# One-core adaLN, linear attention and expert-choice MoE block: the shared FFN ahead of its down products, token lists in another order

## The chip, the core and the metric

The kernel runs on one core of a Trainium2 chip. The metric is the device time of one execution in microseconds; each kernel is run several times and the median is compared. A profile is one more execution, taken by the hardware profiler; its span runs from the first to the last instruction.

## The reference, cut to what matters

Two batches of 1024 tokens with 128 features. Everything is float32.

```python
h = layernorm(x) * (1 + ca) + sa
x = x + ga * linear_attention(h)                  # 16 heads, relu features, decay, W_o
h = layernorm(x) * (1 + cb) + sb
scores = softmax(h @ gate_w.T).transpose(0, 2, 1) # (b, 16 experts, 1024)
topk_w, topk_idx = top_k(scores, 128)             # each expert picks its 128 tokens
e = (gelu(x_tok @ Wg.T) * (x_tok @ Wu.T)) @ Wd.T * topk_w   # hidden 256, per expert
out = scatter_add(e, topk_idx)
shared = (gelu(h @ Ws_g.T) * (h @ Ws_u.T)) @ Ws_d.T         # all tokens, hidden 256
x = x + gb * (out + shared)
```

## The kernel before

Tokens are handled in four groups of 512 (GROUPS, each 4 tiles of 128). The instruction streams of the engines are written out by hand, each in its own block, and are tied by semaphores; every engine takes its instructions in the order of the text. There is no planner. TensorE is `pe`, ScalarE `act`, VectorE `dve`, GpSimd `pool`, and `sp` only issues DMAs. In the profile's rows they are PE, ACT, DVE, POOL and SP.

Opening (PE from L932, to about 43 us): three products of ones (L934) and the modulation vector (L939), then for each group transposes of the normalised tokens (`transposes`, L943, row line L952), `query` (L959), `key` (a bias product L965, then L967), `value` (L975), `sum_kv`, `attend`, `turn_attention` and `project`. ACT brings the results of PE out of PSUM, DVE computes layer norm statistics, POOL half of the normalised rows.

Second norm and routing (to about 52 us): the same transposes, logits (`route`, L1041) and in between the first three products of the shared FFN (`shared_in_up`, L1052, w = 0 to 2). DVE and ACT make the softmax (L725 to L740). POOL multiplies the same values again into `score_rows` (L408), which SP writes to DRAM beside the token rows.

Selection (about 53 to 82 us): PE transposes the scores to one row per (batch, expert, quarter) (L1111). DVE takes the 128 largest of each row in 16 rounds of MAX8 (L789) and MATCH_REPLACE8 (L792), merges two rows (`merged`, 7 stages of one max and one min, L802 and L803, then `common`, L807), and finds the smallest score that is still in (L809). Then it counts (L813, L815), and two small products on PE (`ahead_ps`, `net_ps`, L1134 and L1135) turn the counts into starts. Two scans, `place`, `change` and `begun` (L819 to L839) make the tables for the lists. `begun` compares `steps` (one block of plain slots 0 to 127, then eight blocks, one for each row unit) with a start.

Beside this runs the shared FFN. For each group c there are four products of 512 columns (`shared_in_up`, w = 4c to 4c+3), three PSUM banks in turn (`turns`), so that product w waits until ACT has taken product w-3 out (L545 gelu, L547 copy). POOL multiplies the two halves (L416, `hid_s`, two buffers). `shared_down(c)` (L1057) is two products into the accumulator of the group. PE's order is: in_up of group 0, in_up of group 1, down 0, in_up of group 2, down 1, then a wait for 12 rounds of the selection, in_up of group 3, down 2, then the two small products, then down 3. The product for `gb_row` (L1116) comes ahead of w = 3, and ACT copies `gb_row` (L537) ahead of its first gelu.

Lists (about 82 to 91 us): eight list groups k, each four experts of one batch. `pick(k)` is two products of bfloat16 (L1156, L1157) and for batch 1 a third (L1159), into one of three banks. DVE (batch 0, L844) or ACT (batch 1, L552) compares the result into `passed`. `add_passed(k)` (L1173, four small products) sums it into `lists_ps`, on top of `tiles_passed` (L1142). `take_lists(n)` (DVE, L858 and L859) copies the finished lists out, and POOL then starts the indirect gathers of the token rows (L428). DVE's order is passed 0, passed 2, take 0, passed 4, take 1, passed 6, take 2, take 3.

Experts (about 91 us to the end): 32 units (expert, batch). For each, `turn` transposes the gathered rows (L1200), `gate_up` is eight PE instructions (L1206), `down` four (L1219), and 20 of the 32 units are added back by products with a one-hot matrix (`put_back`, L1230), 12 by an indirect DMA of POOL. At the end `moeT` is gated, transposed, and added to `base_sb`.

Of the kernel before, what the change touches and what calls it, by code (L numbers as in the profile page):

```python
# [38 lines left out]
LATE_ROUND = 12  # L39
# [21 lines left out]
def adaln_moe_block(nc, x, early, attn, bk_row, const, iota, select, wexp, out):  # L61
# [8 lines left out]
    with ctx:  # L70
        def sb(name, shape, dt=F32):
            return ctx.enter_context(nc.sbuf_tensor(name, shape, dt))
# [89 lines left out]
        hid_s = sb("hid_s", [P, 2, FT, GN])  # L162
# [8 lines left out]
        base_sb = sb("base_sb", [P, TILES, D])  # L171
        moeT = sb("moeT", [P, GROUPS, GN])
# [8 lines left out]
        def tiled(p, width=P):  # L181
            return p.rearrange("p (t q) -> p t q", q=width)
# [13 lines left out]
        def gate_col(which, b):  # L196
            return gates[:, which, b:b + 1]
# [166 lines left out]
        def _(pool):  # L364
# [3 lines left out]
            pool.memset(minus[:, :], -1.0).then_inc(tables_set, 1)  # L368

# [37 lines left out]
            pool.wait_ge(rtotal_done, 1)  # L407
# [46 lines left out]
        def _(act):  # L454
# [93 lines left out]

# [6 lines left out]
            act.wait_ge(tables_set, 4)  # L555
# [31 lines left out]
            def gate_moe(g):  # L587

                act.wait_ge(acc_done, g + 1)
                act.activation(moeT[:, g, :], acc[g], ACT.Copy, scale=gate_col(1, g // GPB)).then_inc(moe_act, 1)  # L590
# [7 lines left out]
        def _(dve):  # L598
# [199 lines left out]
            for k in range(STAGES):  # L798
# [31 lines left out]
            dve.tensor_scalar(begun[:, 0, :, :], steps, row_start[:, :], None, op0=ALU.is_ge).then_inc(begun_done, 1)  # L830
# [5 lines left out]
            dve.tensor_scalar(begun[:, 1, :, :], steps, place[:, 0, P - 1:P], None, op0=ALU.is_ge).then_inc(begun_done, 1)  # L836
# [3 lines left out]
                .then_inc(place_steps, 1)  # L840

# [68 lines left out]
            def gate_moe(g):  # L910
                dve.wait_ge(acc_done, g + 1)
                dve.tensor_scalar_mul(moeT[:, g, :], acc[g], gate_col(1, g // GPB)).then_inc(moe_dve, 1)
# [17 lines left out]
        def _(pe):  # L930
# [60 lines left out]
            pe.wait_ge(const_in, 16)  # L991
            transposes(0)
            pe.wait_ge(attn_in, 16)
# [60 lines left out]
            def shared_down(c):  # L1054
                pe.wait_ge(shid_done, (c + 1) * FT)
                for f in range(FT):
                    last = pe.matmul(acc[c], wshared[:, (2 * FT + f) * P:(2 * FT + f + 1) * P], hid_s[:, c % 2, f, :],  # L1057
                                     start=f == 0, stop=False, skip_group_check=True)
                last.then_inc(sdown_mm, 1)
# [47 lines left out]
            shared_in_up(2)  # L1107

            pe.wait_ge(score_done, B)
            for j in range(2):  # L1110
# [3 lines left out]
            pe.wait_ge(gbdiag_done, B)  # L1114
            pe.wait_ge(attT_done, GROUPS)
            pe.matmul(gb_ps[:, 0:B * D], ones[:, 0:P], gb_diag[:, :, :].rearrange("p b d -> p (b d)"), start=True, stop=True)\  # L1116
                .then_inc(gb_mm, 1)
# [12 lines left out]


            pe.wait_ge(select_in, 16)
# [3 lines left out]
            shared_down(GROUPS - 1)  # L1136

            def tiles_passed():
                pe.wait_ge(start_steps, 3)
                pe.wait_ge(begun_done, 2)  # L1140
                for j in range(2):
                    pe.matmul(lists_ps, begun[:, j, 0, :], tiles[:, j, :], start=j == 0, stop=False, skip_group_check=True)  # L1142

            def pick(k):

                e, b = k // B * LISTS, k % B
                rows = slice(32 * (b * 2 + e // 8), 32 * (b * 2 + e // 8) + 32)
                at = slice(1 + e % 8, 1 + e % 8 + LISTS)
                if k >= 3:
                    if (k - 3) % B == 0:  # L1150
                        pe.wait_ge(passed_dve, (k - 3) // B + 1)
                    else:
                        pe.wait_ge(passed_act, (k - 3) // B + 1)
                else:
                    pe.wait_ge(shared_done, 2 * FT * GROUPS)
                pe.matmul(tiled(turns[k % 3]), change[rows, 0, :], begun[rows, 0, at, :], start=True, stop=False)  # L1156
                last = pe.matmul(tiled(turns[k % 3]), change[rows, 1, :], begun[rows, 1, at, :], start=False, stop=b == 0)  # L1157
                if b == 1:
                    last = pe.matmul(tiled(turns[k % 3]), minus[rows.start:rows.start + 1, :],  # L1159
                                     steps[rows.start:rows.start + 1, 0:1, :].to_broadcast([1, LISTS, P]), start=False, stop=True)  # L1160
                last.then_inc(pick_mm, 1)
# [15 lines left out]
            pe.wait_ge(tables_set, 4)  # L1177
# [14 lines left out]
            for k in range(4, LIST_GROUPS):  # L1192
                add_passed(k)
# [55 lines left out]
            def token_major(g):  # L1249
                for t in range(GT):  # L1250
                    last = pe.transpose(room[g][:, t * P:(t + 1) * P], moeT[:, g, t * P:(t + 1) * P], ident)
                last.then_inc(moeT_mm, 1)
# [85 lines left out]
```

## Time and profile before

| | |
|---|---|
| three runs, us | 170.79, 170.91, 171.70 (median 170.91) |
| the profiled execution, us | 171.43 |
| its span, us | 169.5 |
| PE busy | 152.5 us, 90% of the span |
| DVE busy | 105.4 us, 62% |
| POOL busy | 78.9 us, 47% |
| ACT busy | 71.3 us, 42% |
| DMA | 17.34 MB, mean 102 GB/s |

Busy shares are means over stages that have different limits. What counts for a change in one stage is the chain that ends last there. Times inside the profile are counted from the start of the span. "PEclk" in a row is the clock that TensorE was granted in that stretch, as a share of 2.4 GHz: 1.00 is 2.4 GHz, 0.50 is 1.2 GHz. It stands at 1.00 for 18 to 52 us and again from 100 us on, with stretches at the lower level between.

### The profile page before, as it was taken

How to read it: one execution, taken by the hardware profiler on the slowest of the kernel's cores; microseconds unless marked ns; L12 is line 12 of the kernel's file. 1: busy time of each engine (PE TensorE's matmuls, PEld its weight loads, DVE VectorE, ACT ScalarE, POOL GpSimd, SP SyncE). 2: the span in 40 equal slices, each digit the busy share in tenths (PEclk: the TensorE clock that was granted, in tenths of full speed). 3: DMA queues.
4: the chain of work that ended last, by engine and by line, in shares of the span. 5: the costliest groups of instructions: out<-in, count | busy, mean ns of one | idle time of the engine just before them, and what ended most of it. 6: DMA issues, size and time to landing. Idle time of an engine off the chain costs nothing.

```text
span 169.5 us, 2691 instructions
## 1 busy us (share of the span) xinstructions
PE 152.5 (90%) x894; PEld 116.2 (69%) x894; DVE 105.4 (62%) x339; ACT 71.3 (42%) x148; POOL 78.9 (47%) x87
## 2 busy tenths in 40 slices
PE   6979999999797499995877899999999999999990
PEld 2649777998473134443224798999989989898870
DVE  3685158589856999999712063745556275466672
ACT  3445423243763744450132344635445455364520
POOL 1362067020321235541067666877787777881000
PEclk9985899999996569998765579999999999999998
DMA  5997000024271200000012226665475567636416
GB/s 170 336 401 273 0 4 0 0 62 124 62 225 33 26 0 2 0 0 0 4 36 53 63 23 164 150 167 133 117 188 146 110 161 149 146 51 142 124 51 196
DMA packets 18576, 17.34 MB, mean 102 GB/s; under 512 B 3458, under 2 KB 15364, under 8 KB 18564
## 3 DMA queue, kind: packets, MB, share of 16 engines
q1 hardware_dynamic: 15812, 14.04, 26.0%
q0 software_dynamic: 2752, 3.15, 11.7%
q8 instruction: 7, 0.11, 0.3%
q14 instruction: 5, 0.04, 0.1%
HBM read 13.12 MB, written 4.06 MB: 101 GB/s over the span
## 4 chain that ended last, share of the span: by engine, by line
PE 72%; DVE 20%; issue 3%; ACT 2%; POOL 1%; DVEq 0%; ACTq 0%
PE psum L1206 19%; PE psum L1230 11%; PE psum L1219 10%; DVE work L792 4%; DVE best L789 4%; PE psum L934 3%; PE psum L967 3%; PE psum L975 3%; PE psum L1200 3%; PE psum L959 2%; DVE merged L802 2%; PE psum L987 2%; PE psum L952 2%; PE psum L1014 2%; PE psum L1057 2%
## 5 line engine op out<-in xcount | busy, mean ns | idle before, releaser
L428 POOL DMA_INDIRECT xe<-xhat_rows,chosen_row x32 | 32.4, 1012 | 18.0 <-issue 8.8
L1206 PE MATMUL psum<-xeT,wring 128*128 128x128 f32 x256 | 36.5, 289 | 0.6 <-ACT xeT L563 0.6
L1206 PEld LDWEIGHTS psum<-xeT,wring 128*128 128x128 f32 x256 | 33.6, 205 | 2.5 <-issue 0.9
L882 DVE TENSOR_TENSOR hid_e<-gelu_e,psum 128x256 f32<-128x256 f32 x32 | 13.4, 420 | 31.1 <-ACT gelu_e L568 30.8
L438 POOL DMA_INDIRECT base_rows<-weighed,chosen_row x12 | 20.1, 1675 | 5.9 <-issue 3.0
L563 ACT ACTIVATE xeT<-psum,mod,scale_b 128x128 f32<-128x128 f32 x32 | 14.6, 456 | 18.8 <-PE psum L1200 18.8
L1219 PE MATMUL psum<-wring,hid_e 128*128 128x128 f32 x128 | 21.0, 287 | 0.0
L1052 PE MATMUL psum<-hT,wshared 128*128 128x512 f32 x32 | 17.3, 680 | 2.4 <-ACT gelu_s L545 2.4
L568 ACT ACTIVATE gelu_e<-psum 128x256 f32<-128x256 f32 x32 | 12.3, 383 | 14.9 <-PE psum L1206 14.9
L1219 PEld LDWEIGHTS psum<-wring,hid_e 128*128 128x128 f32 x128 | 17.4, 197 | 1.3 <-DVE hid_e L882 0.4
L1230 PE MATMUL psum<-back,eo_hi 128*128 128x512 f32 x40 | 17.4, 435 | 0.0
L416 POOL TENSOR_TENSOR hid_s<-gelu_s,up_s 128x512 f32<-128x512 f32 x8 | 10.1, 1266 | 13.0 <-ACT up_s L547 13.0
L1230 PE MATMUL psum<-back,eo_lo 128*128 128x512 f32 x40 | 15.8, 394 | 0.0
L877 DVE TENSOR_SCALAR back<-iota_sb,chosen_at 128x1024 fp32r<-128x1024 f32 x20 | 15.6, 778 | 0.0
L1052 PEld LDWEIGHTS psum<-hT,wshared 128*128 128x128 f32 x32 | 6.6, 217 | 10.2 <-issue 6.0
L379 POOL TENSOR_SCALAR xhat<-xg,minus_mean,rstd 128x128 f32<-128x128 f32 x8 | 3.7, 468 | 16.5 <-DVE minus_mean L614 16.5
L1200 PE MATMUL psum<-const_sb,xe 128*128 128x128 f32 x32 | 9.4, 292 | 0.6 <-ACT xeT L563 0.6
L1057 PE MATMUL psum<-hid_s,wshared 128*128 128x512 f32 x16 | 9.0, 693 | 0.0
L577 ACT ACTIVATE eo_hi<-psum,xe 128x128 fp32r<-128x128 f32 x20 | 7.3, 367 | 3.5 <-PE psum L1219 2.6
L397 POOL TENSOR_TENSOR xg<-x_sb,bo_gated 128x512 f32<-128x512 f32 x4 | 5.1, 1298 | 7.9 <-DVE bo_gated L750 7.9
L1230 PEld LDWEIGHTS psum<-back,eo_lo 128*128 128x128 f32 x40 | 7.6, 190 | 0.8
L1230 PEld LDWEIGHTS psum<-back,eo_hi 128*128 128x128 f32 x40 | 7.6, 190 | 0.8
(159 smaller groups left out, 250.7 us busy)
## 6 DMA issues: line engine op xcount, KB each, us to landing
wring<-in_wexp SPq DMA_DIRECT2D x16, 384.0 KB, 3.5
x_sb<-in_x SPq DMA_DIRECT2D x4, 256.0 KB, 4.5
base_rows<-xg SPq DMA_DIRECT2D x4, 256.0 KB, 3.2
xhat_rows<-xhat SPq DMA_DIRECT2D x4, 256.0 KB, 3.6
base_sb<-base_rows SPq DMA_DIRECT2D x4, 256.0 KB, 3.5
out_y<-x_sb SPq DMA_DIRECT2D x4, 256.0 KB, 2.5
iota_sb<-in_iota SPq DMA_DIRECT2D x1, 512.0 KB, 6.9
xe<-xhat_rows,chosen_row POOLq DMA_INDIRECT x32, 2.7
```

What stands on the lines that cost most here:

```text
L428: pool.indirect_dma_start(out=xe[:, i % XSLOTS, :], out_offset=None, in_=xhat_rows[b], in_offset=bass.IndirectOffsetOnAxis(ap=chosen_row[: ...
L438: pool.indirect_dma_start(out=base_rows[b], out_offset=bass.IndirectOffsetOnAxis(ap=chosen_row[:, e, b:b + 1], axis=0), in_=weighed[:, sca ...
L563: act.activation(xeT[:, i % GSLOTS, :], xeT_ps[:, (i % GSLOTS) * P:(i % GSLOTS + 1) * P], ACT.Identity, scale=scale_b[:, b:b + 1], bias=mo ...
L568: act.activation(gelu_e[:, i % GSLOTS, :, :], tiled(gu_ps[i % 2][:, 0:F]), ACT.Gelu).then_inc(gelu_done, 1)
L877: dve.tensor_scalar(back[:, k % BSLOTS, :], iota_sb[:, :], chosen_at[:, e, b:b + 1], None, op0=ALU.is_equal).then_inc(back_done, 1)
L882: dve.tensor_tensor(hid_e[:, i % GSLOTS, :, :], gelu_e[:, i % GSLOTS, :, :], tiled(gu_ps[i % 2][:, F:2 * F]), op=ALU.mult).then_inc(hid_do ...
L1052: pe.matmul(tiled(turns[w % 3]), wshared[:, j * P:(j + 1) * P], group(hT, c), start=True, stop=True).then_inc(shared_mm, 1)
L1057: last = pe.matmul(acc[c], wshared[:, (2 * FT + f) * P:(2 * FT + f + 1) * P], hid_s[:, c % 2, f, :], start=f == 0, stop=False, skip_group_ ...
L1200: pe.transpose(xeT_ps[:, (i % GSLOTS) * P:(i % GSLOTS + 1) * P], xe[:, i % XSLOTS, 0:D], ident).then_inc(xeT_mm, 1)
L1206: last = pe.matmul(gu_ps[i % 2][:, j * P:(j + 1) * P], wring[:, w_slot(i), j * P:(j + 1) * P], xeT[:, i % GSLOTS, :], start=True, stop=True)
L1219: last = pe.matmul(eo_ps[:, 0:D], hid_e[:, i % GSLOTS, f, :], wring[:, w_slot(i), (2 * FT + f) * P:(2 * FT + f + 1) * P], start=f == 0, st ...
L1230: last = pe.matmul(acc[b * GPB + c], part[:, k % BSLOTS, :], back[:, k % BSLOTS, c * GN:(c + 1) * GN], start=False, stop=ends and part is ...
```

## The change

1. Opening: one product of ones of 512 columns (`keep_busy(warm_ps, 1)`) is issued on PE after `transposes(0)`.
2. Shared FFN: PE issues w = 3, the `gb_row` product, and then w = 4 to 15 in one row; the four down products follow after the last of them and ahead of the two small products. The wait for 12 rounds (LATE_ROUND) is gone. `hid_s` has four buffers, so POOL no longer waits for a down product. ACT copies `gb_row` after the gelus of group 0. Another product of ones, `keep_busy(acc[0], 1)`, stands between w = 2 and the transposes of the scores.
3. POOL computes `score_rows` after DVE's `scores`, where it waited for `rtotal`.
4. Lists: `steps` has the plain block in the fifth place, between two sets of four. DVE compares the first four blocks at first (512 columns) and the other five (640 columns) after `change`. PE picks 0 and 1, then `tiles_passed`, adds 0, and only then picks 2. DVE's order is passed 0, take 0, passed 2, take 1, passed 4, take 2, passed 6, take 3.
5. Memory: `base_sb` and `moeT` use the space of `xhat` and `hT`; a tile `zeros` is set by POOL at the start and read by nothing.

```diff
+        base_sb, moeT = xhat, hT
...
+            pool.memset(zeros[:, :], 0.0).then_inc(tables_set, 1)
...
-            pool.wait_ge(rtotal_done, 1)
+            pool.wait_ge(score_done, B)
...
                     pool.wait_ge(shared_done, 2 * (c * FT + f + 1))
-                    if c >= 2:
-                        pool.wait_ge(sdown_mm, c - 1)
-                    pool.tensor_tensor(hid_s[:, c % 2, f, :], gelu_s[:, c % 2, f, :], up_s[:, c % 2, f, :],
+                    pool.tensor_tensor(hid_s[:, c, f, :], gelu_s[:, c % 2, f, :], up_s[:, c % 2, f, :],
...
-            act.wait_ge(gb_mm, 1)
-            act.activation(gb_row[:, :, :], tiled(gb_ps[:, 0:B * D]), ACT.Copy).then_inc(gbrow_done, 1)
...
+                if c == 0:
+                    act.wait_ge(gb_mm, 1)
+                    act.activation(gb_row[:, :, :], tiled(gb_ps[:, 0:B * D]), ACT.Copy).then_inc(gbrow_done, 1)
...
-            dve.tensor_scalar(begun[:, 0, :, :], steps, row_start[:, :], None, op0=ALU.is_ge).then_inc(begun_done, 1)
+            dve.tensor_scalar(begun[:, 0, 0:LISTS, :], steps[:, 0:LISTS, :], row_start[:, :], None, op0=ALU.is_ge).then_inc(begun_done, 1)
...
-            dve.tensor_scalar(begun[:, 1, :, :], steps, place[:, 0, P - 1:P], None, op0=ALU.is_ge).then_inc(begun_done, 1)
+            dve.tensor_scalar(begun[:, 1, 0:LISTS, :], steps[:, 0:LISTS, :], place[:, 0, P - 1:P], None, op0=ALU.is_ge).then_inc(begun_done, 1)
...
+            dve.tensor_scalar(begun[:, 0, LISTS:, :], steps[:, LISTS:, :], row_start[:, :], None, op0=ALU.is_ge).then_inc(begun_done, 1)
+            dve.tensor_scalar(begun[:, 1, LISTS:, :], steps[:, LISTS:, :], place[:, 0, P - 1:P], None, op0=ALU.is_ge).then_inc(begun_done, 1)
...
             passed_batch_0(0)
+            take_lists(0)
             passed_batch_0(2)
-            take_lists(0)
+            take_lists(1)
             passed_batch_0(4)
-            take_lists(1)
+            take_lists(2)
             passed_batch_0(6)
-            take_lists(2)
             take_lists(3)
...
+            def keep_busy(bank, n, columns=GN):
+
+                for _ in range(n):
+                    pe.matmul(bank[:, 0:columns], ones[:, 0:P], ones[:, 0:columns], start=True, stop=True)
+
             transposes(0)
+            keep_busy(warm_ps, 1)
...
             shared_in_up(2)
+            pe.wait_ge(x1_done, GROUPS)
+            keep_busy(acc[0], 1)
...
-            for w in range(3, 2 * FT):
+            for w in range(3, 2 * FT * GROUPS):
                 shared_in_up(w)
-            for c in range(1, GROUPS):
-                if c == GROUPS - 1:
-                    pe.wait_ge(max_done, LATE_ROUND)
-                for w in range(2 * FT * c, 2 * FT * (c + 1)):
-                    shared_in_up(w)
-                if c == 1:
-                    pe.wait_ge(x1_done, GROUPS)
-                if c == GROUPS - 1:
+                if w == 3:
...
+            for c in range(GROUPS):
+                if c == GROUPS - 2:
                     pe.wait_ge(gbrow_done, 1)
-                shared_down(c - 1)
+                shared_down(c)
...
-            shared_down(GROUPS - 1)
...
-            tiles_passed()
+            pe.wait_ge(begun_done, 2)
             pe.wait_ge(place_steps, 4)
             pick(0)
             pick(1)
+            tiles_passed()
+            add_passed(0)
             pick(2)
-            add_passed(0)
             pick(3)
```

## Rows read from the trace of the kernel before

**Rows 1.** The page's part 4: the chain that ended last, by engine.
```profile
PE 72%; DVE 20%; issue 3%; ACT 2%; POOL 1%; DVEq 0%; ACTq 0%
```

**Rows 2.** Stretches of the opening: busy PE, PEld, DVE, ACT, POOL; PEclk; DMA.
```profile
9.10:10.10 1.00, 0.00 (x1) 0.03 (x1) 0.96 (x6) 0.78 (x1) 1.00 (x3) 1.00 1.04 412
11.10:17.80 6.70, 6.70 (x27) 5.60 (x26) 4.35 (x24) 3.16 (x6) 2.12 (x4) 0.50 0.69 268
```

**Rows 3.** Chain of waits in the opening: start us, us, what.
```profile
15.63 1.71 PE psum L975 x8
...
20.49 0.89 PE psum L975 x8
```

**Rows 4.** VectorE in order of time, the merge: start us, us, instruction.
```profile
70.35 0.29 DVE L797 TENSOR_TENSOR merged<-best,partner 128x128 f32<-128x128 f32 x1
70.67 1.18 DVE L802 TENSOR_TENSOR merged<-merged 128x64 f32<-128x64 f32 x1
...
72.02 0.23 DVE L802 TENSOR_TENSOR merged<-merged 128x64 f32<-128x64 f32 x1
...
74.00 1.29 DVE L802 TENSOR_TENSOR merged<-merged 128x64 f32<-128x64 f32 x1
...
75.79 1.28 DVE L807 TENSOR_TENSOR common<-merged,partner 128x128 f32<-128x128 f32 x1
```

**Rows 5.** GpSimd in order of time, beside the merge (first and last of three).
```profile
70.51 1.26 POOL L416 TENSOR_TENSOR hid_s<-gelu_s,up_s 128x512 f32<-128x512 f32 x1 [0.45 <-ACT up_s L547]
...
75.66 1.26 POOL L416 TENSOR_TENSOR hid_s<-gelu_s,up_s 128x512 f32<-128x512 f32 x1 [0.45 <-ACT up_s L547]
```

**Rows 6.** Single lines: duration ns min/median/max, first and last start us.
```profile
L789 DVE MAX8 best<-work x15: 427/428/429, 55.8 to 69.5; 128x8 f32<-128x256 f32 x15
...
L740 DVE TENSOR_TENSOR scores<-expd,rtotal x2: 369/522/675, 53.0 to 53.3; 128x128 f32<-128x128 f32 x2
```

**Rows 7.** TensorE in order of time, scores and shared FFN.
```profile
54.04 0.69 PE L1111 MATMUL psum<-const_sb,scores 128*128 128x128 f32 x2 [1.25 <-DVE scores L740]
...
57.97 6.68 PE L1052 MATMUL psum<-hT,wshared 128*128 128x512 f32 x10 [2.38 <-ACT gelu_s L545]
...
66.20 3.60 PE L1052 MATMUL psum<-hT,wshared 128*128 128x512 f32 x8
```

**Rows 8.** Stretches, from the shared FFN to the experts.
```profile
58.00:62.20 4.20, 4.20 (x5) 1.81 (x6) 3.89 (x14) 1.90 (x4) 2.53 (x2) 0.50 0.00 2
62.40:76.60 14.20, 14.20 (x34) 6.03 (x32) 13.29 (x43) 6.57 (x11) 7.27 (x6) 1.00 0.00 1
...
78.90:82.70 3.80, 3.80 (x12) 1.40 (x13) 3.04 (x12) 0.00 (x0) 0.00 (x0) 0.56 0.00 0
...
82.90:86.10 3.20, 2.33 (x18) 0.73 (x14) 1.84 (x5) 1.37 (x2) 0.65 (x1) 1.00 0.00 0
86.30:90.90 4.60, 3.65 (x30) 1.38 (x31) 1.06 (x6) 1.37 (x2) 3.38 (x5) 0.50 0.20 50
...
95.20:99.70 4.50, 4.50 (x22) 4.50 (x22) 1.85 (x4) 1.30 (x3) 2.23 (x3) 0.50 0.14 34
```

**Rows 9.** VectorE in order of time, the first table.
```profile
80.08 0.50 DVE L830 TENSOR_SCALAR begun<-select_sb,row_start 128x1152 bf16<-128x1152 bf16 x1
80.49 0.48 DVE L832 SCALAR_TENSOR_TENSOR place<-above_sum,room_for,least_sum 128x256 f32<-128x256 f32 x1
```

**Rows 10.** Chain of waits, the lists up to the first expert.
```profile
82.31 0.54 PE psum L1156 x2
...
84.50 0.22 PE psum L1157
...
87.45 0.43 PE psum L1157
...
89.50 0.69 DVE passed L844
...
91.11 0.33 PE psum L1200
```

More of the change, by code:

```diff
@@ L38 @@
 WARM = 3
-LATE_ROUND = 12
 LN_EPS = 1e-5
@@ L161, in adaln_moe_block @@
         up_s = sb("up_s", [P, 2, FT, GN])
-        hid_s = sb("hid_s", [P, 2, FT, GN])
+        hid_s = sb("hid_s", [P, GROUPS, FT, GN])
         xe = sb("xe", [P, XSLOTS, D + E])
@@ L170, in adaln_moe_block @@
         eo_lo = sb("eo_lo", [P, BSLOTS, D], F32R)
-        base_sb = sb("base_sb", [P, TILES, D])
-        moeT = sb("moeT", [P, GROUPS, GN])
+        zeros = sb("zeros", [P, P])
+        base_sb, moeT = xhat, hT
         def col(t, table, name):
@@ L589, in gate_moe @@
                 act.wait_ge(acc_done, g + 1)
-                act.activation(moeT[:, g, :], acc[g], ACT.Copy, scale=gate_col(1, g // GPB)).then_inc(moe_act, 1)
+                act.activation(group(moeT, g), tiled(acc[g]), ACT.Copy, scale=gate_col(1, g // GPB)).then_inc(moe_act, 1)
             gate_moe(0)
@@ L911, in gate_moe @@
                 dve.wait_ge(acc_done, g + 1)
-                dve.tensor_scalar_mul(moeT[:, g, :], acc[g], gate_col(1, g // GPB)).then_inc(moe_dve, 1)
+                dve.tensor_scalar_mul(group(moeT, g), tiled(acc[g]), gate_col(1, g // GPB)).then_inc(moe_dve, 1)
             gate_moe(1)
@@ L1056, in shared_down @@
                 for f in range(FT):
-                    last = pe.matmul(acc[c], wshared[:, (2 * FT + f) * P:(2 * FT + f + 1) * P], hid_s[:, c % 2, f, :],
+                    last = pe.matmul(acc[c], wshared[:, (2 * FT + f) * P:(2 * FT + f + 1) * P], hid_s[:, c, f, :],
                                      start=f == 0, stop=False, skip_group_check=True)
@@ L1112, in _ @@
             last.then_inc(scoresT_mm, 1)
[L1114 to L1117, printed above, removed]
-            for w in range(3, 2 * FT):
-                shared_in_up(w)
-            for c in range(1, GROUPS):
-                if c == GROUPS - 1:
-                    pe.wait_ge(max_done, LATE_ROUND)
-                for w in range(2 * FT * c, 2 * FT * (c + 1)):
-                    shared_in_up(w)
-                if c == 1:
-                    pe.wait_ge(x1_done, GROUPS)
-                if c == GROUPS - 1:
+            for w in range(3, 2 * FT * GROUPS):
+                shared_in_up(w)
+                if w == 3:
+                    pe.wait_ge(gbdiag_done, B)
+                    pe.wait_ge(attT_done, GROUPS)
+                    pe.matmul(gb_ps[:, 0:B * D], ones[:, 0:P], gb_diag[:, :, :].rearrange("p b d -> p (b d)"), start=True, stop=True)\
+                        .then_inc(gb_mm, 1)
+            for c in range(GROUPS):
+                if c == GROUPS - 2:
                     pe.wait_ge(gbrow_done, 1)
-                shared_down(c - 1)
+                shared_down(c)
+            pe.wait_ge(shared_done, 2 * FT * GROUPS)
             pe.wait_ge(select_in, 16)
@@ L1135, in _ @@
             pe.matmul(net_ps, net, counted[:, 0:1], start=True, stop=True).then_inc(ahead_mm, 1)
-            shared_down(GROUPS - 1)
             def tiles_passed():
-                pe.wait_ge(start_steps, 3)
-                pe.wait_ge(begun_done, 2)
+                pe.wait_ge(begun_done, 4)
                 for j in range(2):
-                    pe.matmul(lists_ps, begun[:, j, 0, :], tiles[:, j, :], start=j == 0, stop=False, skip_group_check=True)
+                    pe.matmul(lists_ps, begun[:, j, LISTS, :], tiles[:, j, :], start=j == 0, stop=False, skip_group_check=True)
             def pick(k):
@@ L1159, in pick @@
                     last = pe.matmul(tiled(turns[k % 3]), minus[rows.start:rows.start + 1, :],
-                                     steps[rows.start:rows.start + 1, 0:1, :].to_broadcast([1, LISTS, P]), start=False, stop=True)
+                                     steps[rows.start:rows.start + 1, LISTS:LISTS + 1, :].to_broadcast([1, LISTS, P]), start=False, stop=True)
                 last.then_inc(pick_mm, 1)
@@ L1192, in _ @@
             for k in range(4, LIST_GROUPS):
-                add_passed(k)
+                    add_passed(k)
             def turn(i):
@@ L1250, in token_major @@
                 for t in range(GT):
-                    last = pe.transpose(room[g][:, t * P:(t + 1) * P], moeT[:, g, t * P:(t + 1) * P], ident)
+                    last = pe.transpose(room[g][:, t * P:(t + 1) * P], moeT[:, g * GT + t, :], ident)
                 last.then_inc(moeT_mm, 1)
@@ L1309 @@
     own = (unit_of % 8)[:, None] == np.arange(8)[None, :]
-    steps = np.concatenate([np.tile(slots, (P, 1)), np.where(own[:, :, None], slots, f32(-1024)).reshape(P, 8 * P)], axis=1)
+    steps = np.where(own[:, :, None], slots, f32(-1024)).reshape(P, 8 * P)
+    steps = np.concatenate([steps[:, :LISTS * P], np.tile(slots, (P, 1)), steps[:, LISTS * P:]], axis=1)
     columns = np.arange(UNITS)
```

6 lines of the change are left out of this document (3 added, 3 removed).

## Prediction

> **What bounds the kernel now.** I read the page's chain first: PE holds 72% of it and DVE 20% [rows 1]. DVE's share lies in one place, so the next view is the chain in order of time. It shows four stages. From 10 us to about 38 us it is an unbroken row of PE instructions; from 55 to 79 us DVE's rounds and merge; from 82 to 91 us the lists, to and fro between PE and DVE; after that PE again to the end. So a saving on PE counts in the opening and in the experts, and in the selection only what DVE waits for counts.
>
> Then the stretches with their granted clock. PE is at the upper level (2.4 GHz) up to 11.1 us, has a pause from 9.1 to 10.1 us, and then works without a gap from 11.1 to 17.8 us at the lower level, 1.2 GHz [rows 2]. The same eight instructions (L975) cost 1.71 us there and 0.89 us later [rows 3]. In the selection the clock is at the lower level until PE has worked from 57.97 to 62.3 us, then upper, with PE busy for the whole of 62.4 to 76.6 us; it falls again near 79.3 us, is back at 82.8, falls at 86.2, and stays low until 99.8 us [rows 7, 8].
>
> Last, DVE's instructions one by one in the merge. A max of 64 columns takes 0.23 us where it is undisturbed, but 1.18 us at 70.67 and 1.29 us at 74.00; `common` takes 1.28 us where a like instruction of 128 columns takes 0.29 us [rows 4]. Each of the three long ones begins within 0.2 us of the start of a POOL product `hid_s` (three of 1.26 us) and ends with it [rows 5]. They are on the chain.
>
> **The change part by part.** Gains are positive.
>
> *Opening.* The added product of ones is two PE instructions of 512 columns. At the upper level one such instruction takes 0.45 us (3.60 us for eight [rows 7]), so the pair takes 0.9 us and lies in the pause of 1.0 us in which PE waits for ACT [rows 2]. By itself it costs nothing; if it ran over, each us would be on the chain. What it can bring is the clock: PE was idle for that 1.0 us just before the clock fell. If the clock stays up, the 6.8 us from 11.1 to 17.9 shrink. Eight of L975 lose 0.82 of 1.71 us, 48% [rows 3]; 48% of 6.8 us is 3.3 us, and I take 3.2, since small fixed parts don't shrink. What is late next are ACT's query and key copies of group 0, whose start hangs on DVE's statistics and not on PE; in the order of time they would still come just ahead of when PE asks, so the gain stays whole. Bounds 0 (the clock falls anyway) and 3.3. I take the upper one, because the pause that is filled was PE's only one before the fall.
>
> *Ones between w = 2 and the score transposes.* PE is idle 1.25 us before the transposes at 54.04 [rows 7], and the clock is at the lower level there. Two instructions of 0.86 us are 1.7 us, so the transposes start 0.3 to 0.45 us late, on the chain. Against it, the second of DVE's `scores` takes 675 ns and the first 369 [rows 6], with POOL's `score_rows` in the same time; delaying that POOL instruction gives 0.3 us, but only if PE is free. Bounds -0.5 and +0.3; I take -0.3, since the clock there is low in the trace. `score_rows` itself, one us later, is needed only by gathers 30 us on.
>
> *Shared FFN in one row.* Before, PE's first product after the transposes waited for ACT's gelu until 57.97 [rows 7], because ACT first waited for the `gb_row` product and then loaded its table. Now ACT goes straight to the gelu, and PE goes on at 54.9. Left are 13 products of 512 columns (0.90 us each at the upper level [rows 7], 1.7 at the lower) and the `gb_row` product. PE is then busy from 51.4 us on with pauses under 0.1 us. The clock rose after 4.3 us of such work (57.97 to 62.3), 3.9 us (78.9 to 82.8) and 6.8 us (11.1 to 17.9) [rows 2, 7, 8], so I expect it up between 55.3 and 58.2 us. The last product then ends at 67 to 68.5 us, ACT's copy 0.9 us and POOL's product 1.26 us [rows 5] later, at 69 to 70.6. DVE's first merge max starts at 70.67 + 0.3 = 71.0. So all three meetings are gone: 0.95 + 1.06 + 0.99 = 3.0 us [rows 4]. Bounds 1.0 and 3.0. What is late next is nothing but DVE itself. The POOL products now lie beside rounds, which I price at nothing: the 15 MAX8 from 55.8 to 69.5 us all take 427 to 429 ns though POOL's products run beside several [rows 6].
>
> The eight down pairs are 8 x 0.9 = 7.2 us, done near 75, ahead of the counts (78.3 - 3.0 + 0.3 = 75.6). Then PE is empty; the two small products may meet the lower clock: -0.1 (0 to -0.3).
>
> *Tables.* `begun` takes 0.41 us from its start to the next instruction, for 1152 columns [rows 9]; 512 columns should take 0.24 by the columns, with 0.1 fixed. Twice 0.17 is +0.35 (0 to 0.5). The later two fit in the 0.9 us in which DVE waits for pick 0.
>
> *Lists.* Before, from pick 0 to the first `turn` took 91.11 - 82.31 = 8.8 us, with the clock up for some 3.4 us of it [rows 8, 10]. It had come up because down pair 3 filled 78.9 to 82.3 us; that work is gone from there. New sum: 20 list products at 0.22 (upper) or 0.43 us (lower) [rows 10], 4.4 or 8.6; `tiles_passed` 0.3; four additions of 0.25, 1.0; behind the last pick ACT's compare, taken as long as DVE's 0.69 us [rows 10], with its waits and the last addition, 1.1. That is 6.8 us at the upper and 11.0 at the lower level: +2.0 or -2.2 us. The new order takes away DVE's blocks, in which PE waited for `chosen_at`, so PE works almost densely and the clock may come up on the way; I take 9.8 us, -1.0, nearer to the lower level because PE comes from a pause.
>
> *First experts.* Before, dense work began at 95.2 us and the clock rose 4.6 us later [rows 8]. I take 6.3 us, toward the longest seen (6.8), so 1.7 us more at half speed: -0.85 (bounds +0.35 from 3.9 us and -1.1).
>
> *Nothing:* the memset of `zeros` lies in POOL's idle start; the shared space of `base_sb` and `moeT` adds no wait; SP's queue keeps its order; gathers start about as early relative to the lists or earlier.
>
> Sum: 3.2 - 0.3 + 3.0 - 0.1 + 0.35 - 1.0 - 0.85 = 4.3 us. The profiled execution took 171.43 us, so it would take 167.1; the median of the runs is 0.5 us lower, hence 166.6.
>
> **Rivals.**
> A. The clock falls at 11.1 us anyway. For it: the pause is filled with one product only, and its neighbours (two-column products, transposes) are light. Against: 62.4 to 76.6 us holds the upper level once PE has no pause [rows 8]. 166.6 + 3.2 = 169.8.
> B. The lists run mostly at the upper level. For it: dense picks. Against: the stretch 86.3 to 90.9 was busy for 3.65 of 4.6 us and stayed low [rows 8]. Lists +2.0 in place of -1.0: 163.6, a little more with earlier gathers.
> C. The shared FFN stays at the lower level to 62 us as before. Then its last product ends near 70.5 us, two POOL products still meet the merge (2.0 us), and the down pairs run past the counts: 166.6 + 2.2 = 168.8.
> D. Slower: the empty PE before the lists leaves the lower clock for the whole of the lists and far into the experts. Lists at 11.0 us take another 1.2 us; each us at the lower level in the experts costs 0.5. It decides from 6 us more of low clock than I count; with 10 us more it is 166.6 + 1.2 + 5.0 = 172.8. Against: experts' dense work raised the clock in 4.6 us.
> The Trainium skill, page "TensorE: Matmul & The Clock Gate", section "What's actually happening", says that the throttled state is the default and activity lifts it; this speaks for D where PE is left empty, and the trace agrees in that the clock fell near 79.3 us after a pause.
>
> **How the numbers follow.** The forecast has 0.45, A 0.17, B 0.18, C 0.14, D 0.06. A measurement of this kernel tells about 0.5% (0.85 us) from no change. The forecast and B are faster; A (169.8) and C are faster in two thirds and more of their spread; D is slower. That gives 0.84 faster, 0.08 same, 0.08 slower. The range 163.2 to 169.9 leaves out D, part of A and the far end of B.
>
> **What would show it.** Clock at 1.00 through 11 to 18 us and `value` of group 1 ended 3.2 us earlier; L802 all at 0.23 us; L807 at 0.29; POOL's last L416 over before the merge; the transposes of the scores right behind the ones. Wrong if the clock row between 11 and 18 us is 0.50, if MATCH_REPLACE8 stretches beside POOL, or if pick 0 to first turn takes over 11 us.

## The result and the profile after

The changed kernel takes 165.74 us (median of four, 163.85 to 166.32) against 171.31 us (median of four, 170.79 to 172.92) for the kernel before: ratio 0.9623, 95% interval 0.9505 to 0.9741. Forecast were 166.6 us and 163.2 to 169.9. The profiled execution took 163.85 us with a span of 162.0 us, 7.5 us less than the span before. It is the fastest of the four and lies 1.9 us under their median, so a part of the 7.5 us belongs to this one execution and not to the change.

The page of the changed kernel, part 2: the granted clock in 40 slices, and part 4, the chain by engine.

```profile
PEclk9999999999999999997555699999999999999997
...
PE 68%; DVE 20%; ACT 4%; issue 3%; DMA 2%; POOL 1%; DVEq 0%; SPq 0%; ACTq 0%
```

The clock is up from the start to the lists; PE's share of the chain is 68% where it was 72% [rows 1].

The same stretches of the changed kernel: length; busy us of PE, PE's weight loads, DVE, ACT, POOL; granted clock; DMA share; GB/s.

```profile
9.10:10.00 0.90, 0.74 (x2) 0.30 (x2) 0.90 (x4) 0.43 (x1) 0.90 (x3) 1.00 1.00 397
11.10:17.80 6.70, 6.70 (x45) 5.27 (x45) 4.61 (x24) 4.59 (x9) 2.15 (x4) 1.00 0.70 274
...
51.00:69.60 18.60, 18.60 (x44) 8.25 (x44) 17.20 (x65) 8.93 (x16) 10.18 (x9) 1.00 0.07 8
...
75.20:83.90 8.70, 8.26 (x53) 2.63 (x54) 3.71 (x12) 2.75 (x4) 4.27 (x5) 0.50 0.10 28
```

From 11.1 to 17.8 us PE now gets through 45 instructions at 1.00, where it was 27 at 0.50 [rows 2]. From 51.0 to 69.6 us it has no pause. In the lists it works at 1.2 GHz for all of the 8.7 us.

The chain of waits of the changed kernel at the places that the prediction priced: start us, us, what.

```profile
17.12 0.89 PE psum L976 x8
...
50.36 0.45 PE psum L1120 x2
...
50.83 0.44 DVE best L788
...
70.49 0.49 DVE above L812 x2
...
75.17 0.61 PE psum L1159 x2
...
84.07 0.33 PE psum L1204
```

These starts against those before give where the 7.5 us came from. The second `value` was at 20.49 us [rows 3]: 3.4 us. The transposes of the scores were at 54.04 [rows 7]: 3.7. The count that follows the merge was at 77.42 us in the trace of before and is now at 70.49: 6.9. The first pick was at 82.31 and the first expert at 91.11 [rows 10]: 7.1 and 7.0. The rest, 0.5 us, came in the experts.

The merge, as single lines of the changed kernel: duration ns min/median/max, first and last start us.

```profile
L801 DVE TENSOR_TENSOR merged<-merged x7: 224/225/228, 66.7 to 69.1; 128x64 f32<-128x64 f32 x7
...
L806 DVE TENSOR_TENSOR common<-merged,partner x1: 293/293/293, 69.8 to 69.8; 128x128 f32<-128x128 f32 x1
...
L739 DVE TENSOR_TENSOR scores<-expd,rtotal x2: 362/368/374, 49.7 to 49.9; 128x128 f32<-128x128 f32 x2
...
L415 POOL TENSOR_TENSOR hid_s<-gelu_s,up_s x8: 1264/1272/1282, 51.5 to 63.5; 128x512 f32<-128x512 f32 x8
```

All seven max instructions take 0.22 us; of before, the two of 1.18 and 1.29 us and `common` with 1.28 us are gone [rows 4]. POOL's last product starts at 63.5 us, ahead of the merge. `scores` lost its 675 ns instance [rows 6] now that `score_rows` comes behind it.

### The profile page after: what moved, and what is told of

Same layout as the page of the kernel before. It is cut to its first block, busy times and chain, and to the rows that moved or that the text cites. A ratio compares the mean times of both kernels' runs of the same rounds, so it can differ in the third digit from the quotient of the medians.

```text
span 162.0 us, 2696 instructions
## 1 busy us (share of the span) xinstructions
PE 147.3 (91%) x898; PEld 112.4 (69%) x898; DVE 102.5 (63%) x341; ACT 71.0 (44%) x148; POOL 80.2 (50%) x88
## 4 chain that ended last, share of the span: by engine, by line
PE 68%; DVE 20%; ACT 4%; issue 3%; DMA 2%; POOL 1%; DVEq 0%; SPq 0%; ACTq 0%
PE psum L1210 19%; PE psum L1234 11%; PE psum L1223 10%; DVE work L791 5%; DVE best L788 4%; PE psum L968 3%; PE psum L1204 3%; PE psum L960 2%; PE psum L988 2%; PE psum L976 2%; DMA early_sb<-in_early 2%; PE psum L1021 2%; PE psum L1041 2%; PE psum L1159 2%; DVE stats L605 1%
## 5 line engine op out<-in xcount | busy, mean ns | idle before, releaser
L437 POOL DMA_INDIRECT base_rows<-weighed,chosen_row x12 | 21.3, 1778 | 5.3 <-DVE weighed L899 2.6
L1059 PE MATMUL psum<-hT,wshared 128*128 128x512 f32 x32 | 14.7, 599 | 0.2 <-ACT gelu_s L541 0.2
L551 ACT ACTIVATE passed<-psum,half_bias 128x512 bf16<-128x512 f32 x4 | 2.8, 688 | 17.5 <-PE psum L1162 17.5
L1059 PEld LDWEIGHTS psum<-hT,wshared 128*128 128x128 f32 x32 | 5.8, 190 | 5.7 <-issue 5.0
L892 DVE SCALAR_TENSOR_TENSOR eo_lo<-psum,xe,eo_hi 128x128 fp32r<-128x128 f32 x20 | 7.0, 351 | 1.7 <-ACT eo_hi L576 1.2
```

The lines of the kernel that those rows point to most:

```text
L437: pool.indirect_dma_start(out=base_rows[b], out_offset=bass.IndirectOffsetOnAxis(ap=chosen_row[:, e, b:b + 1], axis=0), in_=weighed[:, sca ...
L1059: pe.matmul(tiled(turns[w % 3]), wshared[:, j * P:(j + 1) * P], group(hT, c), start=True, stop=True).then_inc(shared_mm, 1)
```

## The experiments

The runs below were timed in three further calls, each on another chip: first those without the opening's product, without the ones ahead of the transposes, with POOL held back and with the pauses filled; then the control, the old lists and the paired kernels; then the product in the kernel before, the old order of the FFN and the two with ones in the experts. Where two kernels come from different calls, the text says so, and a difference of some tenths of a microsecond between them means nothing. The time of one kernel spreads by 1 to 3 us even in one call. In the profiles the stretches at the lower clock fall elsewhere in each execution. So a time is taken from the median and a mechanism from the rows.

**Without the product of ones in the opening.**

```diff
             transposes(0)
-            keep_busy(warm_ps, 1)
             pe.wait_ge(attn_in, 16)
```

> The changed kernel without the product of ones in the opening. Theory: that one product holds TensorE's clock at 2.4 GHz over 11 to 18 us, worth about 3.3 us; without it the profile shows a granted clock of 0.50 there and the time is 168.5 to 169.5 us (165.7 + 3.3, 0.5 either way). Rival: the clock fell in the kernel before by the chance of that execution, and the gain came from elsewhere; then the time stays at 165 to 166.5 us.

Measured: 169.12 us (168.77 to 169.71), 0.9884 of the kernel before (0.9806 to 0.9961); the changed kernel's ratio is 0.9623. That is 3.4 us over the 165.74 us of the changed kernel, which was timed in another call, and 4.3 us over the 164.82 us of the kernel without the ones ahead of the score transposes (below), timed in the same call and at the changed kernel's ratio, for two instructions of 0.43 us each. The opening without it, stretch and chain:

```profile
9.10:18.90 9.80, 9.03 (x29) 6.43 (x29) 6.68 (x36) 3.84 (x7) 3.48 (x7) 0.50 0.71 282
```

```profile
13.49 2.00 PE psum L968 x8
```

The lower clock is back for about 10 us, even longer than the 6.8 us of the kernel before, and the eight key instructions take 2.00 us where they take 1.09 at the upper level. The theory held.

**Only that product, in the kernel before.**

```diff
             transposes(0)
+            pe.matmul(warm_ps, ones[:, 0:P], ones[:, :], start=True, stop=True)
             pe.wait_ge(attn_in, 16)
```

> The kernel before with nothing but the one product of ones in the opening. Theory: the opening is worth its 3.3 us by itself, 167.4 to 168.8 us, less up to 1 us if this execution's clock dips later. Rival: it is worth it only together with the rest (the later stages meet another clock and give some back): 169 to 170.5 us.

Measured: 168.53 us (166.38 to 169.62) against 171.15 us (167.53 to 173.67) of the kernel before in the same call, so 2.6 us between the medians; the time is in the range of the theory. The two spreads overlap: one of the eleven executions of the kernel before took 167.53 us with nothing added. And the profile of this kernel, of an execution of 169.11 us, doesn't show the mechanism. A stretch, TensorE in order of time with the added product (L993), and the second `value` in the chain:

```profile
9.10:10.10 1.00, 1.00 (x4) 0.77 (x4) 0.96 (x6) 0.47 (x2) 0.92 (x4) 0.50 1.05 412
...
9.53 1.92 PE L993 MATMUL psum<-ones 128*128 128x512 f32 x2
...
19.96 0.89 PE psum L975 x8
```

The clock fell near 7.6 us here, before the product was issued, and came back only at 14.7 us. The product ran at the lower level and stood on the chain with 1.71 us. The opening ended 0.5 us earlier than before (19.96 against 20.49 us [rows 3]). Another 1.3 us of this profile's gain lies in the merge, where two instructions are long instead of three. So that the product by itself keeps the opening's clock up in the kernel before is not shown; the median says only that it is some 2.6 us shorter.

In the changed kernel and its variants that have the product, eleven profiles in all, five show no lower clock in the opening, and six show a dip of 3 to 4 us; without the product it is 6.8 us (before) and 10 us (the run above). The second profile of the changed kernel (the control below) has such a dip. It too began ahead of the product.

```profile
8.70:11.50 2.80, 2.80 (x6) 1.20 (x5) 2.53 (x15) 1.07 (x2) 1.52 (x5) 0.50 0.99 375
```

**Without the product of ones ahead of the score transposes.**

```diff
             shared_in_up(2)
-            pe.wait_ge(x1_done, GROUPS)
-            keep_busy(acc[0], 1)
```

> The changed kernel without the product of ones ahead of the transposes of the scores. Theory: the clock falls near 49 us, the two transposes take 0.69 us in place of 0.45, the shared FFN starts at 1.2 GHz, its last POOL products come 2 us or more later and one or two of them meet the merge (1.0 us each): 166.2 to 168 us. Rival: this product does nothing, as the clock would have stayed up anyway once the opening was kept up: 165 to 166.3 us and a granted clock of 1.00 from 49 to 53 us.

Measured: 164.82 us (164.09 to 165.31), ratio 0.9623 (0.9541 to 0.9706), the same as the changed kernel's. The time lies below the ranges of the theory and of its rival. The clock did fall, which the rival excluded, but from 51.1 to 54.7 us, when the shared FFN was already at work:

```profile
51.10:54.70 3.60, 3.51 (x7) 1.99 (x8) 2.64 (x9) 2.21 (x5) 2.08 (x3) 0.54 0.35 36
```

No price came of it: the POOL products still ended before the merge. No gain of this product can be measured. In the profile of the filled kernel below, which has it, the clock was low there, and it stood on the chain with 1.71 us.

```profile
49.79 1.71 PE psum L996 x2
```

**POOL's last three products held until the merge.**

```diff
                     pool.wait_ge(shared_done, 2 * (c * FT + f + 1))
+                    if c * FT + f >= 2 * GROUPS - 3:
+                        pool.wait_ge(merge_steps, 2)
```

> The changed kernel, but GpSimd holds its last three products of the shared FFN until VectorE's merge begins; nothing else differs. Theory: a VectorE instruction with two SBUF inputs and a GpSimd product shut each other out, so each of the three products of 1.27 us holds up one of the max or min instructions by about 1 us; L801, L802 or L806 show three instructions of about 1.2 us, and the time is 2.5 to 3.5 us longer. Rival: the three long instructions of the kernel before had another cause (TensorE or ScalarE at work beside them), and the merge keeps its 0.22 us instructions: within 0.7 us of the changed kernel.

Measured: 168.92 us (167.86 to 169.94), 3.2 us over the changed kernel in another call and 4.1 us over the kernel without the ones ahead of the transposes (164.82 us) in the same one. From the first max to the count behind the merge it takes 6.9 us here and 3.8 us in the changed kernel, so 3.1 us in the rows. VectorE in order of time in this kernel (the last column is the form):

```profile
68.61 0.23 DVE L803 TENSOR_TENSOR merged<-merged 128x64 f32<-128x64 f32 x1
68.75 1.31 DVE L804 TENSOR_TENSOR merged<-merged 128x64 f32<-128x64 f32 x1
70.10 1.19 DVE L803 TENSOR_TENSOR merged<-merged 128x64 f32<-128x64 f32 x1
71.21 1.30 DVE L804 TENSOR_TENSOR merged<-merged 128x64 f32<-128x64 f32 x1
72.55 0.22 DVE L803 TENSOR_TENSOR merged<-merged 128x64 f32<-128x64 f32 x1
```

and its POOL line of the same stretch:

```profile
68.72 3.71 POOL L417 TENSOR_TENSOR hid_s<-gelu_s,up_s 128x512 f32<-128x512 f32 x3 [7.17 <-DVE merged L798]
```

Three products, three long instructions, each about 1.05 us over its 0.22. TensorE and ScalarE are not what held VectorE: TensorE also works beside the merge of the changed kernel, up to 69.6 us, with no long instruction there, and ScalarE had ended its FFN work at 65.4 us here. The Trainium skill, page "SBUF — State Buffer", section "SBUF: two separate sides", says that a VectorE instruction with two SBUF inputs and a GpSimd instruction that reads SBUF get the shared port one after the other, each for its whole length; by that rule each meeting costs up to one product, 1.27 us, and the trace agrees.

**The old order of the shared FFN.** Down pairs between the groups and the wait for 12 rounds; the rest of the change stays, ScalarE's order included.

```diff
             for w in range(3, 2 * FT * GROUPS):
+                if w == 2 * FT * (GROUPS - 1):
+                    pe.wait_ge(max_done, 12)
                 shared_in_up(w)
...
+                if w >= 2 * FT * 2 - 1 and (w + 1) % (2 * FT) == 0:
...
+                    shared_down((w + 1) // (2 * FT) - 2)
+            shared_down(GROUPS - 1)
```

> The changed kernel with the old order of the shared FFN on TensorE (down pairs between the groups, the wait for 12 rounds ahead of group 3, all four down pairs still ahead of the two small products). Theory: GpSimd's last products fall into the merge again, two or three long max or min instructions of about 1.2 us return, and it is 2.0 to 3.2 us slower than the changed kernel (165.3): 167.3 to 168.5 us. Rival: since ScalarE begins 3 us earlier now, the products are over before the merge even in this order, and only the clock differs: 165 to 166.5 us.

Measured: 165.49 us (164.85 to 168.16), against 165.3 for the changed kernel in another call. My theory missed; the rival's range held, though one product still met the merge. POOL's last two products and VectorE's merge in this kernel:

```profile
66.16 1.27 POOL L415 TENSOR_TENSOR hid_s<-gelu_s,up_s 128x512 f32<-128x512 f32 x1 [2.16 <-ACT up_s L543]
67.88 1.26 POOL L415 TENSOR_TENSOR hid_s<-gelu_s,up_s 128x512 f32<-128x512 f32 x1 [0.45 <-ACT up_s L543]
```

```profile
67.78 0.22 DVE L802 TENSOR_TENSOR merged<-merged 128x64 f32<-128x64 f32 x1
68.03 1.19 DVE L801 TENSOR_TENSOR merged<-merged 128x64 f32<-128x64 f32 x1
69.14 0.21 DVE L802 TENSOR_TENSOR merged<-merged 128x64 f32<-128x64 f32 x1
```

One meeting is left of three. Before, the last two products started at 73.94 and 75.66 us; the merge starts 3 us earlier now, and these products 7.8. So two of the three meetings go without the new order of the down pairs in this execution. What stays in this kernel of the edits that bear on the FFN's start is ScalarE's gelu ahead of `gb_row` and the clock. They were not tried apart by a run, but the rows place them. ScalarE before, then here:

```profile
55.62 0.38 ACT L537 ACTIVATE gb_row<-psum 128x256 f32<-128x256 f32 x1 [3.24 <-PE psum L1116]
...
57.31 0.60 ACT L545 ACTIVATE gelu_s<-psum 128x512 f32<-128x512 f32 x1
```

```profile
51.22 0.60 ACT L541 ACTIVATE gelu_s<-psum 128x512 f32<-128x512 f32 x1
```

The first gelu comes 6.1 us earlier, 3.1 us more than the merge does, now that it no longer stands behind the wait for the `gb_row` product. The other 1.7 us of the 7.8 are gained between the first gelu and the last products, where the clock was at 0.50 up to 62.2 us before [rows 8]. The one meeting of 1.0 us doesn't show against the control's 165.3 us, but the calls are different, so the two medians can't exclude it.

**Lists in the old order, tables and all else as changed.**

```diff
             tiles_passed()
+            pick(2)
             add_passed(0)
-            pick(2)
...
             passed_batch_0(0)
+            passed_batch_0(2)
             take_lists(0)
-            passed_batch_0(2)
+            passed_batch_0(4)
             take_lists(1)
-            passed_batch_0(4)
+            passed_batch_0(6)
             take_lists(2)
-            passed_batch_0(6)
             take_lists(3)
```

> The changed kernel with the old order in the lists (pick 2 ahead of the addition 0; VectorE: passed 0, passed 2, take 0, passed 4, take 1, passed 6, take 2, take 3); tables and the rest as changed. Theory: in the old order TensorE waits for the copied list twice behind VectorE's next block, which the new order avoids; at 1.2 GHz the old order takes 10.0 to 11.0 us against 8.9, and the kernel is 0.6 to 1.5 us slower than the control. Rival: at 1.2 GHz TensorE is the bound in either order and they agree within 0.3 us.

The yardstick of this call was the changed kernel itself:

> The changed kernel once more, as the yardstick for the other runs of this call. Expected near 165.2 us (163.8 to 166.3 so far), in the profile the lists (first pick to first transposition of an expert) at 8.7 to 9.0 us if the clock is at 1.2 GHz in them, as in its first profile.

Measured: control 165.3 us (164.7 to 168.02), ratio 0.9638 (0.9586 to 0.9691); old lists 167.02 us (166.32 to 169.65), ratio 0.9752 (0.9695 to 0.981). 1.7 us, a little over the bound of the theory. Both have the clock at 0.50 throughout the lists. TensorE in the old order, where it waits for the copied list:

```profile
82.84 0.63 PE L1160 MATMUL psum<-begun,change 32*128 32x512 bf16 x1
84.48 0.24 PE L1176 MATMUL psum<-one_col,passed 128*128 128x1 bf16 x4 [1.01 <-DVE chosen_at L860]
...
88.29 0.24 PE L1176 MATMUL psum<-one_col,passed 128*128 128x1 bf16 x4 [0.59 <-DVE chosen_at L860]
```

From the first pick to the first transposition it takes 88.86 - 78.12 = 10.7 us, and 86.04 - 77.26 = 8.8 us in the control. The waits are only a part of the 2.0 us. About 1.0 us is lost ahead of them: the new order issues picks 2 and 3 one right behind the other, and they run side by side, while the old one puts addition 0 between them. From there to pick 6 another 1.05 us is lost, which is the wait of 1.01 us. The tail with the wait of 0.59 us costs 0.25 us more, as the control waits there too, and 0.3 us come back ahead of pick 2. The profile of the old order is of its longest execution (169.65 us), but the clock in the lists is the same in both.

**Picks 4 and 5 side by side** (without the ones ahead of the transposes).

```diff
             pick(4)
-            add_passed(2)
             pick(5)
+            add_passed(2)
             add_passed(3)
```

> The changed kernel without the ones ahead of the score transposes, and with picks 4 and 5 issued side by side (the additions 2 and 3 behind both). Theory: picks of the two batches lie in different groups of 32 rows and run at the same time on the array, as picks 0 and 1 of the profile start together; picks 4 and 5, which were apart, then take 0.8 us less at 1.2 GHz: lists 8.0 to 8.3 us, 0.4 to 0.9 us faster than the control of this call. Rival: the shared start is only how the profile models it, the array takes them in turn, and the lists stay at 8.7 to 9.0 us.

Measured: 164.54 us (163.35 to 166.12), ratio 0.9593 (0.953 to 0.9656) against the control's 0.9638. The intervals overlap, so the time alone does not settle it. The rows do, for the lists. TensorE in this kernel, then in the control, at picks 4 and 5:

```profile
80.17 0.82 PE L1158 MATMUL psum<-begun,change 32*128 32x512 bf16 x2
80.57 0.85 PE L1159 MATMUL psum<-begun,change 32*128 32x512 bf16 x2
81.22 0.63 PE L1161 MATMUL psum<-select_sb,minus 1*128 1x512 bf16 x1
81.78 0.26 PE L1175 MATMUL psum<-one_col,passed 128*128 128x1 bf16 x4
```

```profile
80.92 0.60 PE L1159 MATMUL psum<-begun,change 32*128 32x512 bf16 x1
81.32 0.63 PE L1160 MATMUL psum<-begun,change 32*128 32x512 bf16 x1
...
82.08 0.60 PE L1159 MATMUL psum<-begun,change 32*128 32x512 bf16 x1
82.48 0.63 PE L1160 MATMUL psum<-begun,change 32*128 32x512 bf16 x1
82.91 0.63 PE L1162 MATMUL psum<-select_sb,minus 1*128 1x512 bf16 x1
```

Five products take 81.78 - 80.17 = 1.6 us side by side and 83.47 - 80.92 = 2.55 us apart, with one addition in it; the lists take 84.45 - 76.51 = 7.9 us against 8.8. The additions behind them, whose starts are read and not modelled, come earlier by the same amount, so this is no matter of how a product's end is drawn. The Trainium skill, page "TensorE: Matmul & The Clock Gate", section "The mechanism", says that products in different row groups of the array run at the same time; picks of the two batches lie in rows of different groups of 32, and the trace agrees.

**TensorE's pauses filled with ones.**

```diff
             pe.wait_ge(shared_done, 2 * FT * GROUPS)
+            keep_busy(turns[2], 1)
             pe.wait_ge(select_in, 16)
...
             pe.matmul(net_ps, net, counted[:, 0:1], start=True, stop=True).then_inc(ahead_mm, 1)
+            keep_busy(turns[2], 3)
```

> The changed kernel with ones put into TensorE's pauses of the selection: one product behind the down products, three behind the two small products. Theory: the empty pauses cost the clock; filled, it stays at 2.4 GHz into the lists, the lists take 7.2 to 8.2 us in place of 8.9, and the first experts' low stretch (85 to 92 us) is gone or shorter: 161 to 164.5 us. Rival: the lists are bound by the way to and fro between engines, and the clock falls in them anyway, so that the experts begin low as before: 165 to 167 us.

Measured: 164.93 us (163.05 to 166.12), just above the range of the theory and within the changed kernel's spread. Its lists take 83.81 - 76.28 = 7.5 us with the first picks at 2.4 GHz; in the experts it starts at the lower clock as before.

The same with paired picks and without the ones ahead of the transposes:

> As the run before (paired picks, no ones ahead of the score transposes), and ones in TensorE's pauses of the selection (one product behind the down products, three behind the two small ones). Theory: the clock is at 2.4 GHz at the first picks, lists 7.0 to 7.6 us, and the clock falls later in them, so that the experts begin low all the same: 0.3 to 1.3 us faster than the paired kernel. Rival: what the lists gain is lost again because the experts' stretch at 1.2 GHz is longer by as much; within 0.3 us of the paired kernel.

Measured: 163.94 us (162.95 to 165.66), ratio 0.9555 (0.9505 to 0.9605), 0.6 us under the paired kernel, whose interval overlaps with this one, and 1.4 us under the control. Stretches: the first picks, the rest of the lists, the head of the experts.

```profile
76.20:79.20 3.00, 2.51 (x22) 0.99 (x22) 1.99 (x8) 1.17 (x2) 0.17 (x1) 1.00 0.02 5
79.40:83.20 3.80, 3.59 (x30) 1.25 (x29) 1.62 (x4) 1.38 (x3) 2.89 (x4) 0.50 0.16 39
83.30:87.40 4.10, 2.82 (x15) 2.18 (x14) 0.26 (x2) 1.19 (x3) 3.19 (x4) 0.50 0.26 66
87.50:92.40 4.90, 4.90 (x24) 4.90 (x24) 1.85 (x4) 1.44 (x4) 3.59 (x4) 0.50 0.19 47
```

The lists take 7.1 us, as expected. The clock falls in them and stays low to 92.4 us, although TensorE's longest pauses are in 83.3 to 87.4 us. That is the next thing to fill.

**Two products of ones at the head of the experts**, on top of that.

```diff
             turn(0)
+            keep_busy(gu_ps[1], 1)
             for i in range(UNITS):
...
                 if not i:
                     turn(1)
+                    keep_busy(gu_ps[1], 1)
```

> The filled and paired kernel, with one product of ones in each of TensorE's two waits at the head of the experts (behind the first and the second transposition). Theory: the clock rises once TensorE has no pause, so it rises up to 3.4 us earlier in the experts, and each of these us gives 0.5: 0.5 to 1.7 us faster than the filled and paired kernel (163.9), less 0.2 to 0.9 us where the ones at 1.2 GHz last longer than the wait that they fill. Rival: they cost what they bring: 163.5 to 164.5 us.

Measured: 162.42 us (161.18 to 162.94), against 171.15 us of the kernel before in the same call. Stretches of this kernel:

```profile
80.80:83.10 2.30, 2.09 (x22) 0.81 (x21) 0.93 (x3) 1.15 (x2) 1.80 (x2) 0.50 0.25 64
83.40:87.00 3.60, 3.60 (x12) 2.57 (x12) 0.17 (x2) 0.46 (x1) 2.85 (x3) 0.50 0.25 64
87.20:92.00 4.80, 4.80 (x38) 4.22 (x36) 2.61 (x7) 3.13 (x8) 3.80 (x4) 0.99 0.24 61
```

TensorE is busy for the whole of 83.4 to 87.0 us, where it was busy for 2.82 of 4.1, and from 87.1 us the clock is up: 5.4 us earlier. It does 38 instructions in 4.8 us where it did 24 in 4.9. This is the best kernel with a narrow spread. Its median is 1.5 us under the filled and paired kernel (163.94 us) and 2.9 us under the control (165.3 us), both of another call.

**Three more in the lists.** Ones of 256 columns behind `tiles_passed` and ahead of picks 4 and 6.

```diff
             tiles_passed()
+            keep_busy(turns[2], 1, 256)
             add_passed(0)
...
+            pe.wait_ge(passed_act, 1)
+            keep_busy(turns[1], 1, 256)
             pick(4)
...
+            pe.wait_ge(passed_act, 2)
+            keep_busy(turns[0], 1, 256)
             pick(6)
```

> As the run before, and three products of ones of 256 columns in the lists (behind the marks of the plain block, ahead of picks 4 and 6). Theory: with them the clock stays at 2.4 GHz through the lists into the experts; the lists then take 6.5 to 7.5 us in spite of 1.3 us more work, and the low stretch at the head of the experts is gone: 160.5 to 163 us. Rival: the clock falls in the lists all the same, the ones take 0.9 us each there and push the lists to 8.5 us or more: 164.5 to 166 us.

Measured: 162.46 us in the median, but from 159.25 to 165.36: four of eight at 159.3 to 161.3, four at 163.7 to 165.4. Its profile is of one of the slower executions and shows the rival: the clock falls at 80.5 us and the lists take 85.31 - 77.03 = 8.3 us.

```profile
76.70:80.40 3.70, 3.37 (x26) 1.48 (x28) 2.42 (x9) 1.37 (x2) 0.56 (x1) 0.95 0.02 4
80.60:85.30 4.70, 4.49 (x36) 1.72 (x33) 1.62 (x4) 1.37 (x2) 3.48 (x5) 0.50 0.23 49
```

That the faster ones keep the clock up through the lists is likely and not shown, since no profile of one was taken. What decides between them stays open.

## Why the prediction was right, and where its steps were not

The direction, the size (5.6 us measured, 4.3 forecast) and the range held, but not every step did. The steps below are measured in one profile, whose gain is 7.5 us, 3.2 us more than the sum that was forecast for them; the median is nearer to the forecast than that execution is. Its steps, against the starts in the chain:

- Opening, +3.2: measured 3.4 in the profile, and 3.4 to 4.3 by taking the product away. In the changed kernel the mechanism is shown. The ground for taking the upper bound, that the filled pause was TensorE's only one before the fall, was too strong: in the control the clock fell at 8.2 us, ahead of the product. A dip of 3 to 4 us remained, and the second `value` began at 18.14 us, a gain of 2.4 us. That the profiled execution had no dip was in part luck. Rival A, with no gain at all, falls.
- Ones ahead of the transposes, -0.3: in the profile +0.3 at the start of the transposes and +0.6 at the first MAX8, since the clock was up there and `scores` was 0.3 us shorter; without the product the time is the same. The step leaned on the place of the clock's fall in one execution, and that place moves.
- Three meetings gone, +3.0: the merge gave 3.0 us, and holding three products back cost 3.2. The size is right. The cause within the change was put in part in the wrong place: I gave it to the products in one row, and with the old order of the down pairs two of the three meetings are still gone.
- Tables and small products, +0.25 together: 0.2. The two new `begun` of 512 columns take 0.33 and 0.34 us for 0.50 and 0.51.
- Lists, -1.0, from bounds of 6.8 and 11.0 us: measured 8.9 us, at the lower clock all through. I took the clock as partly up; it was not. And the lower-clock bound was too long by 2.1 us, because I added up 20 products one by one: most picks of the two batches run in pairs. This term was mis-sized; the two errors ran against each other. The new order is worth 1.7 us over the old at that clock, half of it because picks 2 and 3 become a pair, which the prediction had not seen.
- First experts, -0.85: +0.5 in this profile. I took a late rise of 6.3 us after dense work began; it was 3.7.
- Rival B's clock did not come by itself. With the pauses filled it is up for the first picks, and the lists take 7.1 us. Rival D fell: the empty pauses do leave the lists at 1.2 GHz, but filling them brought 0.8 us in the lists and 0.6 us in the median, not six.
- Rival C did not come: the clock was up from 51.0 to 69.6 us.

## What to carry to other kernels

Read the granted clock beside the chain, and look for a single pause ahead of a long stretch at the lower level: one product that nobody reads, put into a wait that exists anyway, was worth 3.4 to 4.3 us in the opening of the changed kernel and, across two calls, about 1.5 us for two of them at the head of the experts. It isn't sure in each execution: where the clock had fallen already, the product ran at 1.2 GHz and cost up to 1.7 us on the chain. The one ahead of the score transposes gave nothing. So try each alone, and look at more than one profile. When VectorE's short instructions with two SBUF inputs have a few outliers the length of a GpSimd product, move that product to another stretch; the MAX8 instructions here kept their 427 to 429 ns beside such products [rows 6].

## What the runs showed of the hardware that was not expected

Picks that contract over 32 rows in different groups overlap when they are issued one behind the other, with nothing else done for it: five products take 1.6 us at 1.2 GHz, up to the next addition, where one alone takes 0.43 us [rows 10]. And the stretches at the lower clock move between executions of one and the same kernel: in the opening none in the first profile and 8.2 to 11.6 us in the control, around the score transposes none and 49.4 to 52.7 us. At half speed these two stretches, 6.7 us together, cost up to 3.4 us, an estimate of which only the part on the chain counts; the second `value` was 1.0 us later in the control than in the first profile.
